# Loads on ScalarE's queue, weight splits moved ahead and products of zeros before the first scores of a 16-head layer stack

## What was changed

Batch 1's rows and w_k of pair 0 are issued by ScalarE, ahead of everything else on it, instead of SyncE; on SyncE's queue the constants now go behind w_q. On GpSimd, the memset of `wo_hi` goes first and signals `warm`; rstd of batches 0 and 1 come one behind the other, and the remainders of w_q and w_k follow at once, ahead of the rstd of batches 2 and 3 and without the waits for `xn`. TensorE multiplies the zeros in `wo_hi` into the bank `Y_`, which nobody reads then: nine products (128 columns by 512) before the transposes of batch 0, one between those of batches 0 and 1, and five behind them.

```diff
--- before.py
+++ after.py
@@ -188,6 +188,7 @@
         cast_done = sem("cast_done")
         gwh_done = sem("gwh_done")
         init_done = sem("init_done")
+        warm = sem("warm")
         ones_done = sem("ones_done")
         s1_ps, s1_done = sem("s1_ps"), sem("s1_done")
         out_st = sem("out_st")
@@ -286,7 +287,6 @@
         def _(sp):
             xv = x_in.rearrange("(n p) d -> p n d", p=P)
             sp.dma_start(acc[:, 0:2, :], xv[:, 0:2, :]).then_inc(x_ld[0], 16)
-            sp.dma_start(const[:, 0:K_TRI], consts[:, 0:K_TRI]).then_inc(const_ld, 16)
 
             def load_qk(ph, wq_d, wk_d, cols):
                 sp.dma_start(w_raw[:, 0, :, :], wq_d.rearrange("(c p) n -> p c n", p=P)[:, :, cols]).then_inc(ph.wqk_ld, 16)
@@ -304,8 +304,8 @@
                 sp.dma_start(wo[:, :, :], wo_d[rows, :].rearrange("(h p) n -> p h n", p=P)).then_inc(ph.wo_ld, 16)
 
             pair0 = slice(0, 2 * P)
-            sp.dma_start(acc[:, 2:4, :], xv[:, 2:4, :]).then_inc(x_ld[1], 16)
-            load_qk(a, a_wq, a_wk, pair0)
+            sp.dma_start(w_raw[:, 0, :, :], a_wq.rearrange("(c p) n -> p c n", p=P)[:, :, pair0]).then_inc(a.wqk_ld, 16)
+            sp.dma_start(const[:, 0:K_TRI], consts[:, 0:K_TRI]).then_inc(const_ld, 16)
             for b in (2, 3):
                 sp.dma_start(acc[:, 2 * b:2 * b + 2, :], xv[:, 2 * b:2 * b + 2, :]).then_inc(x_ld[b], 16)
             sp.dma_start(bq[:, :], a_bq).then_inc(bias_ld, 16)
@@ -360,10 +360,10 @@
         @block.gpsimd
         def _(pool):
             g = nc.gpsimd
+            g.memset(wo_hi[:, :, :].bitcast(F32), 0.0).then_inc(warm, 1)
             g.memset(minus_half[:, :], -0.5).then_inc(init_done, 1)
             g.memset(s1[:, :], 0.0).then_inc(init_done, 1)
             g.memset(ws2[:, :], 0.0).then_inc(init_done, 1)
-            g.memset(wo_hi[:, :, :].bitcast(F32), 0.0)
             g.memset(wo_lo[:, :, :].bitcast(F32), 0.0)
             g.memset(oT_hi[:, 1, :, :].bitcast(F32), 0.0)
 
@@ -395,14 +395,13 @@
 
             pool.wait_ge(init_done, 1)
             ln_rsqrt(0, 0)
+            ln_rsqrt(0, 1)
+            split_tail(a, 0, 0)
+            split_tail(a, 0, 1)
             g.memset(oT_lo[:, 1, :, :].bitcast(F32), 0.0)
-            ln_rsqrt(0, 1)
-            pool.wait_ge(norms[0].xn, 4)
-            split_tail(a, 0, 0)
             ln_rsqrt(0, 2)
             ln_rsqrt(0, 3)
             pool.wait_ge(norms[0].xn, TILES)
-            split_tail(a, 0, 1)
             split_tail(a, 0, 2)
             g.memset(accT[:, :, :], 0.0)
             pool.wait_ge(bias_ld, 16 * 4)
@@ -518,6 +517,8 @@
         @block.scalar
         def _(act):
             s = nc.scalar
+            act.dma_start(acc[:, 2:4, :], x_in.rearrange("(n p) d -> p n d", p=P)[:, 2:4, :]).then_inc(x_ld[1], 16)
+            act.dma_start(w_raw[:, 1, :, :], a_wk.rearrange("(c p) n -> p c n", p=P)[:, :, 0:2 * P]).then_inc(a.wqk_ld, 16)
             act.wait_ge(const_ld, 16)
             s.activation(ident_bf[:, :], ident, ACT.Copy).then_inc(cast_done, 1)
 
@@ -1406,9 +1407,18 @@
                 ins.then_inc(ph.y_ps, 1)
 
 
+            def wake(count):
+
+                for _ in range(count):
+                    mm(Y_, wo_hi[:, 0, 0:P], wo_hi[:, :, :], start=True, stop=True)
+
+            pe.wait_ge(warm, 1)
+            wake(9)
             pe.wait_ge(const_ld, 16)
             transpose_x(0, 0, 2)
+            wake(1)
             transpose_x(0, 1, 3)
+            wake(5)
             pe.wait_ge(xts[0].lo, 2)
             for j in range(NA):
                 if j == 4:
```

## The program it belongs to

```python
x = x + attn_a(layernorm(x), w_q, b_q, w_k, b_k, w_v, b_v, w_o, b_o)
x = x + ffn(layernorm(x), weight, w_scale, bias)
x = x + attn_b(layernorm(x), Wq, Wk, Wv, Wg, Wo, Ws1, Ws2, bs2, g_norm_weight)
x = x + ffn(layernorm(x), weight, w_scale, bias)

# attn_a
q = (query @ w_q + b_q).reshape(4, 256, 16, 128)
k = (query @ w_k + b_k).reshape(4, 256, 16, 128)
v = (query @ w_v + b_v).reshape(4, 256, 16, 128)
logits = einsum('bthd,bThd->bhtT', q, k) * rsqrt(128)
logits = logits - 1e10 * (1 - mask)            # causal
weights = softmax(logits)
attn = einsum('bhtT,bThd->bthd', weights, v).reshape(4, 256, 2048)
out = attn @ w_o + b_o
```

## The kernel as it stood

| | us |
|---|---|
| median of 3 runs | 822.16 |
| lowest, highest | 821.42, 823.87 |
| span of the profiled execution, first to last instruction | 819.7 |
| TensorE busy in the span | 770.2 (94%) |
| VectorE, ScalarE, GpSimd busy | 581.3, 435.4, 285.7 |
| mean granted TensorE clock | 0.985 |

### One profiled run, no edit

The page is one execution under the profiler, slowest core; times in us unless marked ns, Lnnn a source line. Parts: engine busy times, 40 slices in busy tenths (PEclk is TensorE's granted clock), DMA queues, the critical chain, the costliest instruction groups (busy, mean ns, idle before and its releaser), DMA issues.

```text
span 819.7 us, 14465 instructions
## 1 busy us (share of the span) xinstructions
PE 770.2 (94%) x4556; PEld 654.7 (80%) x4556; DVE 581.3 (71%) x1502; ACT 435.4 (53%) x1188; POOL 285.7 (35%) x291
## 2 busy tenths in 40 slices
PE   5899999999999995799999999999999999999963
PEld 4788888888888883478888888888888888888852
DVE  4555555555555558878887888798879888887686
ACT  3555565555556542465556465656564665555420
POOL 6311020201102014444536346355364463553222
PEclk9999999999999999899999999999999999999997
DMA  6110101101010100100101001001010010000001
GB/s 226 40 52 13 38 13 38 51 0 51 13 38 13 51 1 14 53 0 14 54 0 54 10 13 51 0 13 51 0 33 31 13 51 0 13 0 0 1 1 52
DMA packets 23653, 23.74 MB, mean 29 GB/s; under 512 B 2369, under 2 KB 23361, under 8 KB 23506
## 3 DMA queue, kind: packets, MB, share of 16 engines
q1 hardware_dynamic: 23634, 23.51, 9.0%
HBM read 22.45 MB, written 1.05 MB: 29 GB/s over the span
## 4 chain that ended last, share of the span: by engine, by line
PE 90%; DVE 5%; POOL 1%; ACT 1%; issue 1%; DMA 1%; SPq 0%; DVEq 0%; ACTq 0%; POOLq 0%
PE ps L1276 22%; PE ps L1483 11%; PE ps L1385 7%; PE ps L1283 5%; PE ps L1306 5%; PE ps L1349 3%; PE ps L1390 3%; PE ps L1495 3%; PE ps L1520 3%; PE ps L1325 3%; PE ps L1507 2%; PE ps L1402 2%; PE ps L1537 2%; PE ps L1539 2%; PE ps L1509 2%; PE ps L1508 2%
## 5 line engine op out<-in xcount | busy, mean ns | idle before, releaser
L1276 PE MATMUL ps<-xT_hi,w_hi 128*128 128x512 f32 x256 | 110.4, 431 | 5.3 <-DVE rot L1012 3.6
L1276 PE MATMUL ps<-xT_hi,w_lo 128*128 128x512 f32 x256 | 102.0, 399 | 0.0
L1276 PE MATMUL ps<-xT_lo,w_hi 128*128 128x512 f32 x256 | 101.5, 396 | 0.0
L1042 DVE TENSOR_TENSOR wt<-ps,const 128x384 f32<-128x384 f32 x128 | 68.2, 554 | 40.4 <-PE ps L1496 20.4
L383 POOL TENSOR_TENSOR w_lo<-w_raw,w_hi 128x512 fp32r<-128x512 f32 x32 | 40.8, 1285 | 155.8 <-ACT w_hi L535 154.1
L439 POOL TENSOR_TENSOR rot_s<-rot_s,const 128x512 f32<-128x512 f32 x64 | 82.1, 1293 | 21.1 <-ACT rot_s L678 21.1
L580 ACT ACTIVATE wt<-wt,negmax 128x128 f32<-128x128 f32 (+1 forms) x128 | 56.7, 444 | 28.2 <-DVE negmax L906 28.2
L894 DVE TENSOR_TENSOR v<-ps,bv_b 128x256 f32<-128x256 f32 x64 | 27.0, 422 | 51.9 <-PE ps L1283 51.9
L697 ACT ACTIVATE v<-ps 128x256 f32<-128x256 f32 x64 | 24.5, 382 | 72.4 <-PE ps L1483 72.2
L1276 PEld LDWEIGHTS ps<-xT_hi,w_hi 128*128 128x128 f32 x256 | 49.0, 192 | 15.1 <-issue 4.5
L1031 DVE RECIPROCAL enz<-zs 128x128 f32<-128x128 f32 x64 | 60.3, 943 | 1.0 <-ACT zs L684 1.0
(11 more groups left out here) (170 smaller groups left out, 2236.9 us busy)
## 6 DMA issues: line engine op xcount, KB each, us to landing
w_raw<-a_w_q SPq DMA_DIRECT2D x8, 256.0 KB, 2.8
w_raw<-a_w_k SPq DMA_DIRECT2D x8, 256.0 KB, 3.2
wv<-a_w_v SPq DMA_DIRECT2D x8, 256.0 KB, 3.4
wo<-a_w_o SPq DMA_DIRECT2D x8, 256.0 KB, 2.7
w_raw<-b_Wq SPq DMA_DIRECT2D x8, 256.0 KB, 2.7
w_raw<-b_Wk SPq DMA_DIRECT2D x8, 256.0 KB, 3.3
wc<-b_Wv SPq DMA_DIRECT2D x8, 256.0 KB, 3.5
wc<-b_Wg SPq DMA_DIRECT2D x8, 256.0 KB, 3.7
```

The source lines that it names most:

```text
L1042: d.tensor_tensor(dst, src[:, 0:384], tri3, ALU.mult).then_inc(done, 1)
L1276: ins = mm(PJ[n[0]], w[:, m, c, h * P:(h + 1) * P], x[:, c, cols], start=(t == 0), stop=(t == len(terms) - 1))
```

## A guess before measuring

The prediction took TensorE as the bound for 94% of the span. Earlier start (1.0 us) and faster products (2.4 us) made 3.4 us, cut by the bias wait to 2.8 to 3.3: 822.16 - 3.0 = 819.2 us, range 817.8 to 821.5.

## Timing with the edit

The kernel needs nearly the same time, 0.34% less.

| | before | changed |
|---|---|---|
| median of 14 runs, us | 823.04 | 821.24 |
| lowest, highest, us | 820.97, 826.27 | 817.51, 823.12 |
| ratio, 95% interval | | 0.9966 (0.9952 to 0.998) |
| span of the profiled execution, us | 819.7 | 821.3 |
| mean granted clock of it | 0.985 | 0.976 |

The ratio is 0.34% or 2.8 us less, with an interval from 1.6 to 4.0 us. The profiled execution of the changed kernel took 823.12 us, the longest of its fourteen, so its trace is read for what happened in it, not for the size of the gain.

A forecast was written before the change was run, and what follows sets the result against it.

The forecast's parts named there:

- The total: Whole kernel: 819.2 us (822.16 - 3.0), range 817.8 to 821.5; chance of faster by over 0.3% 0.57.
- The start of the projections: Prologue: batch 1's rows land earlier, so q0 starts near 10.4 us instead of 11.42, saving 1.0 us.
- The speed of the products: First twelve projection products: zeros while TensorE waits make them start 0.23 us apart instead of 0.43, saving 2.4 us.
- its strongest way to no change: Zeros end microseconds before the first real product, TensorE slows again, only 1.0 us stays: 821.2 us; within 0.3% had 0.37.
- the forecast's picture: Projections q0 to k1: early start and fast products, ending near 16.3 us against 19.60, 3.3 us at best.
- The bias as the new limit: q0's copy waits for the scaled bias, at best 0.5 us earlier (12.6 us), so k0 starts at about 13.5 us.
- What was said to shift as a whole: Behind the projections: scores, v and the softmax chain move with the earlier start, TensorE staying the bound for 94%.

## Afterwards

### Why the prediction held in total and missed in its parts

**The main cause.** The measured gain is 2.8 us (ratio 0.9966, interval 0.9952 to 0.998; 0.9983 in a second measurement). It comes from the earlier load of batch 1's rows together with GpSimd's new order, and not from the products of zeros: with these taken out of the changed kernel it took 0.9955 of the time before, then 0.9973 beside 0.9983 for the changed kernel on the same chip. By itself neither half moves the start of the projections forward. The loads alone took 0.9993 (0.9974 to 1.0012), because the memset of `oT_lo` (0.95 us) stood between the two rstd and the projections began at 11.52 us, against 11.42 and 11.89 in the two traces with the old prologue. The order alone took 1.002 (1.0003 to 1.0036), because the rows were late as before and the weight split ran beside the normalisation; the projections began at 12.93 us. Both together, without zeros, bring the start to 10.46 and 10.71 us. That the halves need each other is read from these single traces; by the times alone the loads alone are not clearly behind both together, as the intervals overlap.

**The total, forecast as 3.0 us less.** It measured 2.8 us less, then 1.4. That the total came out near the forecast is luck: 2.4 us of its sum were to come from the zeros, which brought nothing measurable here, and only 1.0 us from the earlier start, which carried the gain.

**The start of the projections, forecast at 10.4 us.** Batch 1's statistics began at 5.01 us instead of 5.90, behind those of batch 0, which came later than before (4.12 against 3.53), and the first transposes began at 7.20 us instead of 7.63, hardly sooner, as forecast. The projections then began at 10.46 and 10.71 us in the traces without zeros, but at 12.14 and 11.65 us in those of the changed kernel. This step failed for the changed kernel, for two reasons. The first was not seen: the change takes away GpSimd's wait for batch 1's normalisation, and the first weight split now starts at 7.59 us, in the middle of it. The two tiles took 1.69 us against 0.73 us before, one of them 1361 ns against 412 at most. In four of the six traces with the split moved and no wait, the pair took 1.69 to 1.80 us; in the other two the split started only at 7.68 and 8.20 us, with VectorE in or past the second tile, and the pair took 0.73 and 0.74. With the wait put back they took 0.74 us, and the projections began at 10.16 us. The second reason is the five zeros behind the transposes: they ran slow, 2.5 us in all, and ended after the rows were ready at 11.57 us.

The Trainium skill, page "SBUF — State Buffer", section "Who interferes with whom", says that VectorE in one of its two-port modes and GpSimd contend for one pair of ports, and that the one that issues first keeps it for its whole instruction. The trace agrees as far as its rows go: the split's first instruction ran from 7.59 to 8.88 us, and the long tile began at 7.68 and ended at 9.04. In the other three traces with a long tile it also ended 0.1 to 0.2 us after that instruction of GpSimd. No row shows in which mode the tile ran, and in two of these traces the tile is recorded as starting some 0.03 us ahead of the split, so the records don't settle which of the two issued first.

**The speed of the products, forecast as 12 x 0.20 = 2.4 us saved.** The mechanism is real, but in the changed kernel the clock did not last. With the zeros alone added to the kernel before, all twelve products of q0 and q1 ran fast and the kernel took 0.9976 of the time. In the changed kernel's profiled execution the clock rose with the nine zeros, TensorE then had nothing to do from 5.1 to 7.2 us, and from 7.8 us the clock was back at 1.2 GHz, for the second transposes, the five zeros and the first six products. So six products were saved at 0.20 us, 1.2 us, against some 0.8 us by which the zeros held the first one back (11.57 to 12.34). The forecast named this as its strongest way to no change, and it happened in part. Without the five, eleven products were slow and the kernel took 0.9986.

The one trace in which the forecast's picture came out is that with GpSimd's wait put back: the clock stayed at 2.4 GHz, all 24 products were fast, they ended at 15.90 us where 16.3 was forecast, and the loop over pairs began 3.25 us earlier than before. TensorE was idle ahead of the first transposes there as well (5.5 to 7.15 us), but not between the two groups of transposes, where it idled for about 1.0 us in the changed kernel. In two other traces the clock fell only behind that second gap, which the long normalisation makes, at 9.3 and 9.4 us; but in the changed kernel's first trace it had fallen at 7.8 us, ahead of it. So it isn't shown what decides whether the clock holds.

The Trainium skill, page "TensorE: Matmul & The Clock Gate", section "Part 1: The HAM clock gate", says that one kernel starts with a different number of slow matmuls from run to run. The traces agree: in two traces of the changed kernel six and then two or three products began slow, in two of the changed kernel without zeros nine and eleven, and in two of the old prologue twelve and thirteen.

**The bias as the new limit, forecast to hold k0 until 13.5 us.** It held nothing. The scaled bias was made at 11.21 us, not at 12.6. It was made at 11.21 to 11.57 us in the seven traces with the new loads and at 12.49 to 13.07 in the four with the old ones, so it comes about 1.3 us earlier, not 0.5. Of this 0.95 us is issue time: two loads fewer stand ahead of `bo_b` on SyncE's queue, and it was issued at 4.76 us instead of 5.71. The forecast took the DMA engines for full; from 5 to 10 us they moved 368 to 385 GB/s with the new loads and 302 to 368 with the old ones.

**What was said to shift as a whole, with TensorE as the bound for 94% of the span.** It shifted, but the 94% is TensorE's busy share, and ahead of the loop TensorE waits 2.7 us. The wait that ends last there is not the one that the chain names. The loop over pairs starts 6.6 us after GpSimd begins to add `bo_b` (4.58 us) in every trace but one: 21.16 and 27.76 before, 20.64 and 27.21 changed, 17.93 and 24.51 with the wait put back. VectorE's scaling of the softmax stands still until that add ends. In the changed kernel its first piece began at 24.01 us and took 1296 ns, the add ended at 25.22 (20.64 + 4.58), the next piece went on at 25.23, and the chain calls this time "issue". Only with the zeros alone had the add ended ahead of the scaling (at 23.91 us); there the four pieces took 1.01 us instead of 1.93.

The add in turn starts 4.3 us after ScalarE begins to copy q1 out of its bank (16.87 and 21.16 us before, 16.29 and 20.64 changed, 15.05 and 19.33 with the zeros alone), for w_v's high part, its remainder and the memset of `accT` lie between the two. So what moves the loop is the end of q1, not that of k1. That is why the zeros alone, which made q0 and q1 fast and then left TensorE waiting for the second weight split, started the loop 1.3 us earlier although q0 to k1 ended only 0.34 us earlier.

**What stays open.** The executions of one kernel differ by 3 to 7 us over ten runs or more, more than any part here. They differ with the granted clock: of 79 executions of the kernel before, 14 had a mean of 0.985 and took 820.6 to 822.2 us; those at 0.977 took 823.3 to 826.2. Of 18 executions of the changed kernel without zeros 13 were at 0.985, of 26 of the changed kernel four. The last two shares can't be set side by side: with the zeros the slow stretch from 7.8 to 14.7 us is on record, and it alone takes 0.004 off the mean clock of the profiled execution, while the same kind of stretch without zeros reads 1.00. Two more slow stretches of that execution, from 28.3 us on and near 312 us, are in none of the four traces at 0.985, and nothing here says why they come in one execution and not in another; zeros ahead of the loop did not gather the executions. Where no zeros run early, executions at the same mean clock can be compared: at 0.985 the changed kernel without zeros took 1.7 and 0.6 us less than the kernel before on the same chip, the loads alone 0.3 us less, the order alone 2.2 us more (medians of 3 to 7 executions). That is near what the traces show of the start, 0.7 to 1.0 us earlier without zeros; that the rest of the gain goes with the clock is argued, not shown.

Whether the zeros would pay with the normalisation undisturbed wasn't tried as a pair of its own: with the wait put back and the zeros in, the kernel took 0.9961, without both wait and zeros 0.9955, with intervals of 0.0014 to each side. The shortest times of all belong to kernels with the zeros (817.51 us changed, 817.59 with the wait put back, 819.61 without zeros), so they may pay in those executions in which the clock holds; neither of the two with zeros has a trace.

### What to carry to other kernels

An earlier load reaches the bound engine only when everything between the two has moved as well: here one memset of 0.95 us on GpSimd, between two steps that the rows need, kept the projections where they were. Before a wait is taken away to start work sooner, look at what the other engine does in that time; the wait may have kept GpSimd off VectorE. Filler products help only while the clock that they raised is still up when the real ones start, and those right ahead of the real ones can hold them back: five took 2.5 us at the slow clock here, and 1.4 us at the fast one.

### What the runs showed of the hardware

- VectorE's `tensor_scalar` on f32 in SBUF took 407 ns alone and 1361 ns when a GpSimd `tensor_tensor` of 1.29 us had just begun. A GpSimd memset of 0.95 us did the same (1016 ns for one tile). Beside the GpSimd add of 4.58 us a piece of 128x128, some 0.3 us alone, took 1296 ns. In each case VectorE's instruction ended 0.1 to 0.2 us after GpSimd's, and the chain of waits calls this time "issue" or counts it as busy.
- The granted clock of a trace reads 1.00 ahead of its first recorded change, although products then start 0.43 us apart, the spacing of 1.2 GHz; the spacing tells the truth there.
- The clock can fall again soon: after nine products of zeros from 1.3 us on and a gap of 1.4 to 3.0 us it fell at 7.8, 8.3, 9.3 and 9.4 us in four traces, and not at all in a fifth with a gap of 1.6 us.
- With two of the early loads issued by ScalarE, the last of the four bias loads, which stayed on SyncE's queue, was issued 0.95 us earlier, and the bias was in about 1.3 us earlier (11.21 to 11.57 us against 12.49 to 13.07).
